# The opening's gathers released one by one in a recommender's recurrent kernel

## Chip, cores, metric

One core of a Trainium2 chip. The metric is device time in microseconds, the median of three runs.

## The reference

A batch of 512 users, each with 50 recent items, one candidate and one user id. A GRU runs over the 50 gathered embeddings (width 128), an attention network scores each of its states against the candidate, a second recurrence (an attention-weighted GRU) runs over the states with these scores, and a small network with two batch normalizations gives one number for each user:

```python
u_e = user_emb[user_features[:, 0]]
c_e = cand_emb[candidate_features[:, 0]]
r_e = recent_emb[t][recent_features[:, t]]            # for each t of 50
r, z = sigmoid(i_r + h_r), sigmoid(i_z + h_z)         # GRU step
n = tanh(i_n + r * h_n);  h_new = (1 - z) * n + z * h
unit = concat([hs, c, hs - c, hs * c]);  att = three layers on unit
u = att * u;  h_new = (1 - u) * h + u * h_hat         # second recurrence
z1 = prelu(bn(concat([u_e, c_e, h_final]) @ dnn_W1 + dnn_b1))
out = prelu(bn(z1 @ dnn_W2 + dnn_b2)) @ dnn_W3 + dnn_b3
```

## The kernel before

States and inputs lie with the 128 features on partitions and the 512 users in the columns of one bank. The program is written by hand, one instruction stream for each engine, tied by semaphores. A step t has the GRU step t, and LAG = 5 steps behind it the second recurrence of step t - 5. So steps 0 to 4 are the **opening** (GRU alone), steps 5 to 49 are steady, steps 50 to 54 close. Steps 6 to 37 stand in a hardware loop of RING = 8 steps; the rest is unrolled. Below, state k is the h that step k writes, and h_ready has the value k + 1 once it is written; z_ready has k + 1 once z of step k is.

The embeddings of step k come by **gather k**: four indirect DMAs of 128 rows, issued by POOL (line 301), into rows[k % 8]; AHEAD = 4 steps before they are used. TensorE turns them (turn_x, line 661, x(k) below) into ps_x as soon as all four have landed, ACT and VectorE split the turned x into two parts (lines 371, 496), and three matmuls for each gate use them. TensorE runs its list in order: opening_step k (line 716) does the matmuls of state k - 1 with the r, n and z weights (lines 722 to 724), the input matmuls of step k + 1, in step 2 the turn of the candidate rows, then turn_x of x(k + 2). In step 4 attention_1 (line 695) for states 0 to 3 stands behind the z matmul; it waits for four products hc = h * cand_t. ACT's list in an opening step: r (390), z (405), n (410), the split of x(k + 2) (371), h_hi (427). VectorE's: rhn (520), n_pre (528), zh (540), in step 4 att_v1 (550), which waits for attention_1, then zn (554), h (571), x_lo (496), h_lo (580). VectorE makes hc(0) and hc(1) in step 3 (lines 543, 583).

POOL's list before the change (line 313 on): gather 0, gathers 1 to 3, the candidate's four gathers (gather_fixed, line 306), then steps. Step k of the opening waits at line 330 for an h_ready that has nothing to say before step 4 (value 1 there), issues gather k + 4 (lines 338 and 360), and in step 3 places the indices of gathers 8 to 11 (line 327), makes hc(2) and hc(3) (line 357) and then issues gather 7. Step 4 issues the first quarter of gather 8, makes hc(0) of the next group after attention_1, and issues the rest. From step 5 on POOL makes zh (335), su (345) and hc (357) between gathers. SP loads the weights and, for each group of four steps, stores the scores and spreads them over the partitions; it is not touched.

Of the kernel before, what the change touches and what calls it, by code (L numbers as in the profile page):

```python
# [29 lines left out]
G = P // A  # L30
LAG = 5
FIRST = LAG + 1
RING = 8
AHEAD = 4
# [15 lines left out]
def recommender(nc, recent_idx, user_idx, cand_idx, user_emb, cand_emb, recent_emb,  # L50
# [7 lines left out]
    with ExitStack() as ctx:  # L58
# [119 lines left out]
        r_ready, z_ready, n_ready = map(sem, ("r_ready", "z_ready", "n_ready"))  # L178
        rhn_ready, n_pre_ready, zh_ready, zn_ready = map(sem, ("rhn_ready", "n_pre_ready", "zh_ready", "zn_ready"))
        h_ready, h_hi_ready, h_lo_ready, hc_ready = map(sem, ("h_ready", "h_hi_ready", "h_lo_ready", "hc_ready"))  # L180
# [18 lines left out]
        def exists(i, k):  # L199

            return 0 <= RING * i + k < T if isinstance(i, int) else True

        def count(eng, semaphore, value):

            if not isinstance(value, int) or value > 0:
                eng.wait_ge(semaphore, value)
# [5 lines left out]
        def group(i, k):  # L212
            return (RING // G) * i + k // G

        def opening(i, k):

            return isinstance(i, int) and RING * i + k < LAG

        def pieces(gru):

            if gru:
                return ((slice(0, B), ps_a, ps_a),)
            return (HALVES[0], ps_a, ps_nh), (HALVES[1], ps_z, ps_nx)
# [7 lines left out]
        def run(eng, step):  # L232

            for k in range(FIRST):
                step(0, k)
            with eng.Fori(0, LOOPS) as i:
                for k in range(FIRST, FIRST + RING):
                    step(i, k)
            for k in range(FIRST, T + LAG - RING * LOOPS):
                step(LOOPS, k)  # L240
# [37 lines left out]
        @block.gpsimd  # L278
        def _(pool):
            nc.gpsimd.iota(idx_off[:], pattern=[[CANDS, T + 2], [0, NC]], base=0,  # L280
                           channel_multiplier=0).then_inc(offsets_made, 1)
            nc.gpsimd.memset(identity[:], 0.0).then_inc(identity_step, 1)
            pool.wait_ge(identity_step, 1)
            nc.gpsimd.affine_select(out=identity[:], in_=identity[:], compare_op=ALU.not_equal, fill=1.0,
                                    base=0, pattern=[[-1, P]], channel_multiplier=1).then_inc(identity_step, 1)

            def place_indices(i, k):

                half = (k // AHEAD) % 2
                if not (isinstance(i, int) and RING * i + k < 2 * AHEAD):  # L290

                    last = k - AHEAD - 1
                    pool.wait_ge(gathered[last % RING], 16 * NC * (i + last // RING + 1))
                nc.gpsimd.tensor_copy(idx_now[:, half], idx_all[:, bass.ds(RING * i + k, AHEAD), :])\
                    .then_inc(idx_copied, 1)

            def gather(i, k, chunks=range(NC)):

                for c in chunks:  # L300
                    nc.gpsimd.indirect_dma_start(  # L301
                        rows[:, k % RING, c, :], None, recent_emb,
                        bass.IndirectOffsetOnAxis(ap=idx_now[:, (k // AHEAD) % 2, k % AHEAD, c:c + 1], axis=0))\
                        .then_inc(gathered[k % RING], 16)

            def gather_fixed(f, table):

                for c in range(NC):
                    nc.gpsimd.indirect_dma_start(
                        fix_rows[:, f, c, :], None, table,  # L310
                        bass.IndirectOffsetOnAxis(ap=fix_idx[:, f, c:c + 1], axis=0)).then_inc(fix_gathered[f], 16)

            pool.wait_ge(idx_ready, 1)
            place_indices(0, 0)
            pool.wait_ge(idx_copied, 1)
            gather(0, 0)
            pool.wait_ge(idx_ready, 3)
            place_indices(0, AHEAD)
            pool.wait_ge(idx_copied, 2)
            for k in range(1, AHEAD):  # L320
                gather(0, k)
            gather_fixed(1, cand_emb)

            def step(i, k):
                t = RING * i + k
                if (k + 1) % AHEAD == 0 and exists(i, k + 1 + AHEAD):
                    place_indices(i, k + 1 + AHEAD)
                    pool.wait_ge(idx_copied, (RING // AHEAD) * i + (k + 1) // AHEAD + 2)
                if opening(i, k):
                    count(pool, h_ready, t + AHEAD - RING + 1)  # L330
                elif exists(i, k):

                    pool.wait_ge(z_ready, t + 1)
                    count(pool, h_ready, t)
                    nc.gpsimd.tensor_tensor(zh[:], z[:], h[:, (k - 1) % RING, :], ALU.mult).then_inc(zh_ready, 1)  # L335
                first_group = opening(i, k) and k == G - 1
                if exists(i, k + AHEAD) and not first_group:
                    gather(i, k + AHEAD, (0,))
                if exists(i, k - LAG):

                    s = t - LAG
                    cols = pieces(exists(i, k))[-1][0]
                    pool.wait_ge(spread[(k - LAG) % G], 16 * group(i, k - LAG) + 16)
                    pool.wait_ge(au_ready, s + 1)
                    nc.gpsimd.tensor_tensor(su[:, cols], au[:, cols],  # L345
                                            score_all[:, ((k - LAG) // G) % 2, (k - LAG) % G, cols],
                                            ALU.mult).then_inc(su_ready, 1)

                if exists(i, k) and not (opening(i, k) and k < G - 1):  # L350
                    if first_group:
                        pool.wait_ge(fix_copied, 1)
                    if k % G == 0:
                        pool.wait_ge(att1_done, group(i, k))
                    for j in range(2 if first_group else k, k + 1):
                        pool.wait_ge(h_ready, t - k + j + 1)
                        nc.gpsimd.tensor_tensor(hc[:, j % G, :], h[:, j % RING, :], cand_t[:], ALU.mult)\  # L357
                            .then_inc(hc_ready, 1)
                if exists(i, k + AHEAD):
                    gather(i, k + AHEAD, range(NC) if first_group else (1, 2, 3))  # L360
                if isinstance(i, int) and t == T - AHEAD:
                    gather_fixed(0, user_emb)

            run(pool, step)

        @block.scalar
        def _(act):
# [13 lines left out]
            def step(i, k):  # L381
# [31 lines left out]
                if aug:  # L413
                    for p, (cols, reset, _) in enumerate(pieces(gru)):
                        act.wait_ge(ar_done, aug_count(s, p))
                        nc.scalar.activation(ar[:, cols], reset[:, cols], ACT.Sigmoid, bias=col(AUG_R)).then_inc(ar_ready, 1)  # L416
# [16 lines left out]
                if aug:  # L433
                    for p, (cols, _, candidate) in enumerate(pieces(gru)):
                        act.wait_ge(ah_done, aug_count(s, p))
                        nc.scalar.activation(hhat[:, cols], candidate[:, cols], ACT.Tanh, bias=col(AUG_H))\  # L436
                            .then_inc(hhat_ready, 1)
# [7 lines left out]
        def _(dve):  # L445
# [65 lines left out]
            def step(i, k):  # L511
# [50 lines left out]
                if aug:  # L562
                    old = ah[:, (k - LAG - 1) % 2, :]
                    for p, (cols, _, _) in enumerate(pieces(gru)):
                        dve.wait_ge(ar_ready, aug_count(s, p))
                        count(dve, ah_ready, aug_count(s - 1))
                        nc.vector.tensor_tensor(rh[:, cols], ar[:, cols], old[:, cols], ALU.mult).then_inc(rh_ready, 1)  # L567
# [358 lines left out]
```

## Time and profile before

| what | us |
|---|---|
| median of three runs (lowest, highest) | 638.31 (637.98, 639.34) |
| span of the profiled execution, first to last instruction | 650.6 |
| VectorE busy in the span | 573.9 (88%) |
| TensorE busy | 554.0 (85%) |
| GpSimd (POOL) busy | 444.5 (68%) |
| ScalarE (ACT) busy | 319.4 (49%) |

Of the profiled execution no time of its own is given beside its span; the median is of other executions of the same program, without the profile. In the rows, PE is TensorE's matmul, DVE VectorE, POOL GpSimd; "idle" is time in which the engine stood before that instruction, and the releaser is what ended it; "remote" or "another core or an unknown queue" is a releaser that the profile could not name. A row with xN merges N like instructions.

### The profile page before, as it was taken

To read this page: it belongs to the slowest core of one execution; us is meant where nothing else is said; L and a number is where in the kernel's file an instruction comes from. 1 tells how busy PE (TensorE), PEld (TensorE's weight loads), DVE (VectorE), ACT (ScalarE), POOL (GpSimd) and SP (SyncE) were. 2 spreads that over 40 slices of the span, in tenths; PEclk is the share of its full clock that TensorE was granted. 3 is DMA by queue.
4 is the path that set the end of the run, shared out by engine and by line. 5 is a ranking of instruction groups with operands and counts; after the bars stand their busy time and mean duration, and the time that the engine had idled before them with its cause. 6 is when DMAs were issued, how large, how long until landed. Compare 5 with 4: busy or idle time off the path is not lost.

```text
span 650.6 us, 7492 instructions
## 1 busy us (share of the span) xinstructions
PE 554.0 (85%) x2320; PEld 370.4 (57%) x2320; DVE 573.9 (88%) x777; ACT 319.4 (49%) x501; POOL 444.5 (68%) x371
## 2 busy tenths in 40 slices
PE   4457888989988988989889989889899899888983
PEld 2224466656665665665665656656666666655670
DVE  6326799999999999999999999999999989989566
ACT  1214555644654654555555555556546545535441
POOL 6760788687787787787886886886877868734010
PEclk9857999999999999999999999999999989989995
DMA  5310321212322310321311412323112112201000
GB/s 104 56 44 2 37 81 30 84 22 29 82 25 23 81 28 20 89 24 17 92 20 21 93 21 29 79 28 71 33 30 81 26 22 81 26 4 66 32 3 0
DMA packets 15740, 28.27 MB, mean 43 GB/s; under 512 B 5302, under 2 KB 5815, under 8 KB 15724
## 3 DMA queue, kind: packets, MB, share of 16 engines
q0 software_dynamic: 6656, 13.64, 14.7%
q1 hardware_dynamic: 9068, 14.44, 6.8%
q8 instruction: 7, 0.11, 0.1%
q14 instruction: 9, 0.07, 0.0%
HBM read 27.96 MB, written 0.11 MB: 43 GB/s over the span
## 4 chain that ended last, share of the span: by engine, by line
DVE 51%; PE 19%; issue 14%; ACT 9%; another core or an unknown queue 4%; DMA 1%; POOL 0%; DVEq 0%; ACTq 0%
DVE h_lo L580 10%; DVE h L571 8%; DVE ah_lo L531 6%; DVE zn L554 4%; DVE rh L567 4%; DVE rhn L520 3%; DVE keep L611 3%; DVE take L614 3%; ACT h_hi L427 3%; ACT ar L416 2%; DVE rh_lo L576 2%; ACT rh_hi L423 2%; PE ps_att L714 2%; DVE x_lo L496 2%
## 5 line engine op out<-in xcount | busy, mean ns | idle before, releaser
L301 POOL DMA_INDIRECT rows<-recent_emb,idx_now x200 | 218.5, 1092 | 49.0 <-issue 42.5
L345 POOL TENSOR_TENSOR su<-au,score_all 128x512 f32<-128x512 f32 (+1 forms) x50 | 71.7, 1434 | 68.9 <-ACT au L419 66.1
L357 POOL TENSOR_TENSOR hc<-h,cand_t 128x512 f32<-128x512 f32 x48 | 78.9, 1644 | 35.7 <-DVE h L571 19.7
L335 POOL TENSOR_TENSOR zh<-z,h 128x512 f32<-128x512 f32 x45 | 64.0, 1423 | 31.1 <-ACT z L405 27.4
L580 DVE TENSOR_TENSOR h_lo<-h,h_hi 128x512 fp32r<-128x512 f32 x50 | 76.5, 1529 | 5.1 <-ACT h_hi L427 4.7
L571 DVE TENSOR_TENSOR h<-zh,zn 128x512 f32<-128x512 f32 x50 | 67.3, 1345 | 0.4
L416 ACT ACTIVATE ar<-ps_a,sm 128x512 f32<-128x512 f32 (+1 forms) x50 | 33.4, 667 | 64.2 <-PE ps_a L777 53.8
L405 ACT ACTIVATE z<-ps_z,bias_z 128x512 f32<-128x512 f32 x50 | 34.5, 689 | 55.7 <-PE ps_z L669 45.0
L390 ACT ACTIVATE r<-ps_r,bias_r 128x512 f32<-128x512 f32 x50 | 34.4, 688 | 46.2 <-PE ps_r L755 40.5
L576 DVE TENSOR_TENSOR rh_lo<-rh,rh_hi 128x512 fp32r<-128x512 f32 x45 | 50.6, 1124 | 2.0
L436 ACT ACTIVATE hhat<-ps_a,sm 128x512 f32<-128x512 f32 x45 | 30.9, 687 | 40.6 <-PE ps_a L792 40.6
L554 DVE SCALAR_TENSOR_TENSOR zn<-z,n 128x512 f32<-128x512 f32 x50 | 49.6, 991 | 1.4 <-ACT n L410 1.4
L496 DVE TENSOR_TENSOR x_lo<-ps_x,x_hi 128x512 fp32r<-128x512 f32 x50 | 34.1, 683 | 18.7 <-ACT x_hi L371 12.6
L792 PE MATMUL ps_a<-rh_lo,w_hi 128*128 128x512 f32 x45 | 22.3, 496 | 31.2 <-DVE rh_lo L576 31.2
L427 ACT ACTIVATE h_hi<-h 128x512 fp32r<-128x512 f32 x50 | 31.5, 631 | 35.2 <-DVE h L571 32.4
L520 DVE SCALAR_TENSOR_TENSOR rhn<-ps_nh,sm,r 128x512 f32<-128x512 f32 x50 | 37.3, 747 | 10.9 <-issue 8.5
L531 DVE TENSOR_TENSOR ah_lo<-ah,ah_hi 128x512 fp32r<-128x512 f32 x44 | 46.4, 1054 | 0.0
L567 DVE TENSOR_TENSOR rh<-ar,ah 128x512 f32<-128x512 f32 (+1 forms) x55 | 36.1, 658 | 10.8 <-ACT ar L416 10.1
L371 ACT ACTIVATE x_hi<-ps_x 128x512 fp32r<-128x512 f32 x50 | 29.3, 586 | 33.2 <-PE ps_x L658 17.6
L667 PE MATMUL ps_a<-h_hi,w_hi 128*128 128x512 f32 (+1 forms) x95 | 42.7, 450 | 0.1
L410 ACT ACTIVATE n<-n_pre,sm 128x512 f32<-128x512 f32 x50 | 36.0, 720 | 10.5 <-issue 7.6
L618 DVE TENSOR_TENSOR ah<-take,keep 128x512 f32<-128x512 f32 (+1 forms) x55 | 34.9, 642 | 4.7
(194 smaller groups left out, 1470.8 us busy)
## 6 DMA issues: line engine op xcount, KB each, us to landing
score_all<-score_dram SPq DMA_DIRECT2D x50, 256.0 KB, 4.0
rows<-recent_emb,idx_now POOLq DMA_INDIRECT x200
w<-weights SPq DMA_DIRECT2D x1, 576.0 KB
w<-weights SPq DMA_DIRECT2D x2, 192.0 KB, 2.8
score_dram<-score SPq DMA_DIRECT2D x13, 8.0 KB
idx_raw<-recent_idx SPq DMA_DIRECT2D x1, 100.0 KB, 2.0
w<-att_w SPq DMA_DIRECT2D x1, 64.0 KB
w_diag<-att_w SPq DMA_DIRECT2D x4, 4.0 KB
```

Of the source, the lines that this page charges most:

```text
L301: nc.gpsimd.indirect_dma_start(rows[:, k % RING, c, :], None, recent_emb, bass.IndirectOffsetOnAxis(ap=idx_now[:, (k // AHEAD) % 2, k % AH ...
L335: nc.gpsimd.tensor_tensor(zh[:], z[:], h[:, (k - 1) % RING, :], ALU.mult).then_inc(zh_ready, 1)
L345: nc.gpsimd.tensor_tensor(su[:, cols], au[:, cols], score_all[:, ((k - LAG) // G) % 2, (k - LAG) % G, cols], ALU.mult).then_inc(su_ready, 1)
L357: nc.gpsimd.tensor_tensor(hc[:, j % G, :], h[:, j % RING, :], cand_t[:], ALU.mult)\
L427: nc.scalar.activation(h_hi[:, k % RING, :], h[:, k % RING, :], ACT.Copy).then_inc(h_hi_ready, 1)
L520: nc.vector.scalar_tensor_tensor(out=rhn[:], in0=ps_nh[:], scalar=col(HH_N), in1=r[:], op0=ALU.add, op1=ALU.mult).then_inc(rhn_ready, 1)
L531: nc.vector.tensor_tensor(ah_lo[:], last_aug, ah_hi[:].bitcast(fp32), ALU.subtract)\
L554: nc.vector.scalar_tensor_tensor(out=zn[:], in0=z[:], scalar=1.0, in1=n[:], op0=ALU.subtract, op1=ALU.mult).then_inc(zn_ready, 1)
L567: nc.vector.tensor_tensor(rh[:, cols], ar[:, cols], old[:, cols], ALU.mult).then_inc(rh_ready, 1)
L571: nc.vector.tensor_tensor(h[:, slot, :], zh[:], zn[:], ALU.subtract).then_inc(h_ready, 1)
L576: nc.vector.tensor_tensor(rh_lo[:], rh[:], rh_hi[:].bitcast(fp32), ALU.subtract).then_inc(rh_lo_ready, 1)
L580: nc.vector.tensor_tensor(h_lo[:, slot, :], h[:, slot, :], h_hi[:, slot, :].bitcast(fp32), ALU.subtract).then_inc(h_lo_ready, 1)
```

## The change

In the opening, POOL's gathers are no longer issued in one row. Gather 3 is issued after a wait for z of step 0, the candidate's gathers after z of step 1 (at the start of POOL's step 0), gather 4 after state 1, gather 5 after state 2, gather 6 after state 3. POOL's steps 3 and 4 wait for states 3 and 4 at their start. Nothing else changes: the same gathers, in the same order on POOL's list, and the same products. (Ahead of gather 0 and between gathers 0 and 2 nothing is changed.)

```diff
--- before.py
+++ after.py
@@ -317,9 +317,10 @@
             pool.wait_ge(idx_ready, 3)
             place_indices(0, AHEAD)
             pool.wait_ge(idx_copied, 2)
-            for k in range(1, AHEAD):
+            for k in range(1, AHEAD - 1):
                 gather(0, k)
-            gather_fixed(1, cand_emb)
+            pool.wait_ge(z_ready, 1)
+            gather(0, AHEAD - 1)
 
             def step(i, k):
                 t = RING * i + k
@@ -327,7 +328,11 @@
                     place_indices(i, k + 1 + AHEAD)
                     pool.wait_ge(idx_copied, (RING // AHEAD) * i + (k + 1) // AHEAD + 2)
                 if opening(i, k):
-                    count(pool, h_ready, t + AHEAD - RING + 1)
+
+                    if k == 0:
+                        pool.wait_ge(z_ready, 2)
+                        gather_fixed(1, cand_emb)
+                    pool.wait_ge(h_ready, k + 2 if k < G - 1 else k + 1)
                 elif exists(i, k):
 
                     pool.wait_ge(z_ready, t + 1)
```

## Rows read from the trace of the kernel before

**Rows 1.** The page: its first line, and of part 4 the shares by engine.

```profile
span 650.6 us, 7492 instructions
...
DVE 51%; PE 19%; issue 14%; ACT 9%; another core or an unknown queue 4%; DMA 1%; POOL 0%; DVEq 0%; ACTq 0%
```

**Rows 2.** Timeline, steps 0 to 2: start us, length us, engine, operation [idle <-releaser].

```profile
16.98 0.69 ACT L405 ACTIVATE z<-ps_z,bias_z 128x512 f32<-128x512 f32 x1
...
22.90 0.60 PE L658 MATMUL ps_x<-identity,rows 128*128 128x128 f32 x4
...
23.34 1.02 PE L722 MATMUL ps_r<-h,w 128*128 128x512 f32 x2
...
25.05 1.02 PE L724 MATMUL ps_z<-h,w 128*128 128x512 f32 x2
...
27.94 0.60 ACT L371 ACTIVATE x_hi<-ps_x 128x512 fp32r<-128x512 f32 x1 [7.58 <-remote]
...
32.18 0.69 ACT L390 ACTIVATE r<-ps_r,bias_r 128x512 f32<-128x512 f32 x1 [3.12 <-remote]
...
41.98 0.69 ACT L405 ACTIVATE z<-ps_z,bias_z 128x512 f32<-128x512 f32 x1 [9.11 <-remote]
...
49.80 0.60 ACT L371 ACTIVATE x_hi<-ps_x 128x512 fp32r<-128x512 f32 x1 [6.53 <-remote]
...
50.81 0.68 ACT L390 ACTIVATE r<-ps_r,bias_r 128x512 f32<-128x512 f32 x1
```

**Rows 3.** Timeline, POOL alone, opening.

```profile
10.27 0.97 POOL L301 DMA_INDIRECT rows<-recent_emb,idx_now  x1 [0.27 <-POOL idx_now L294]
...
20.29 0.94 POOL L301 DMA_INDIRECT rows<-recent_emb,idx_now  x1 [0.30 <-issue]
...
34.04 0.94 POOL L301 DMA_INDIRECT rows<-recent_emb,idx_now  x1 [0.30 <-issue]
...
44.51 1.10 POOL L301 DMA_INDIRECT rows<-recent_emb,idx_now  x1 [0.30 <-issue]
...
65.21 1.28 POOL L357 TENSOR_TENSOR hc<-h,cand_t 128x512 f32<-128x512 f32 x1 [2.63 <-DVE h L571]
...
66.64 1.29 POOL L301 DMA_INDIRECT rows<-recent_emb,idx_now  x1
```

**Rows 4.** Timeline, states and first matmuls of steps 1 to 4.

```profile
44.10 0.69 DVE L571 TENSOR_TENSOR h<-zh,zn 128x512 f32<-128x512 f32 x1
...
55.17 0.69 DVE L571 TENSOR_TENSOR h<-zh,zn 128x512 f32<-128x512 f32 x1
...
58.14 1.81 PE L722 MATMUL ps_r<-h,w 128*128 128x512 f32 x2
...
64.44 0.69 DVE L571 TENSOR_TENSOR h<-zh,zn 128x512 f32<-128x512 f32 x1
...
65.18 1.12 PE L722 MATMUL ps_r<-h,w 128*128 128x512 f32 x2
...
67.96 1.06 PE L703 MATMUL ps_att<-h,w_hs 128*32 128x512 f32 x8
...
72.64 0.68 DVE L571 TENSOR_TENSOR h<-zh,zn 128x512 f32<-128x512 f32 x1
```

**Rows 5.** Timeline, last issue of gather 1 and the turn that waits for it.

```profile
14.05 0.94 POOL L301 DMA_INDIRECT rows<-recent_emb,idx_now  x1 [0.30 <-issue]
...
18.46 0.66 PE L658 MATMUL ps_x<-identity,rows 128*128 128x128 f32 x4 [0.82 <-DMA rows<-recent_emb,idx_now]
```

**Rows 6.** Windows: stretch, length, busy by engine, clock granted, DMA share, GB/s.

```profile
30.00:46.00 16.00, 6.43 (x15) 3.97 (x16) 3.44 (x5) 1.98 (x3) 12.18 (x13) 0.50 0.23 52
...
46.60:47.00 0.40, 0.40 (x2) 0.16 (x2) 0.00 (x0) 0.00 (x0) 0.00 (x0) 1.00 0.02 0
```

**Rows 7.** Timeline, step 5: POOL's zh and VectorE's h that reads it.

```profile
79.92 1.30 POOL L335 TENSOR_TENSOR zh<-z,h 128x512 f32<-128x512 f32 x1 [1.24 <-ACT z L405]
...
82.58 0.68 DVE L571 TENSOR_TENSOR h<-zh,zn 128x512 f32<-128x512 f32 x1
```

## The prediction

> **What bounds the kernel now.** I read the page first: the span, and the chain that ended last [rows 1]. The chain is VectorE for half its length, and 4% of it (26 us) is put down to "another core or an unknown queue". On one core nobody else exists, so that is the thing to find. In the timeline it is four waits of ACT for "remote", 7.58 + 3.12 + 9.11 + 6.53 us, all before 50 us [rows 2]; the view of waits after 75 us has none. The change touches this stretch alone; what follows runs in a steady beat that it leaves alone.
>
> The timeline says what "remote" is. TensorE's turn of x(2) started at 22.90 and ends in the record at 23.50; ACT, with nothing else to do, takes it at 27.94. The r matmul of step 1 (23.34, ends 24.36) is taken at 32.18, the z matmul (25.05, ends 26.07) at 41.98; in step 2 the turn of x(3) is taken at 49.80, and r follows it at 50.81 without a wait [rows 2]. So TensorE's finished work reaches its readers 4 to 16 us late, in order, from 23.5 to 49.8 us and never again. What goes on at the time: POOL issues gathers from 10.27 to 45.61, 28 in a row at 1.25 us each [rows 3]. Lateness begins about 13 us into the row and ends 4.2 us after the last gather. The row of five gathers that starts at 66.64 has none. Gathers in a row are the suspect, and the change breaks the row.
>
> **But is it in the time?** The span is 650.6 us [rows 1], the median in the table 638.31. A timed run has to cover the same work, so at least 12.3 us of this profiled execution is missing from the timed runs (1.9%), more if anything lies around the span. The late completions are the one stretch that a time could lose as a block. The Trainium skill (Runtime: NRT & Kernel Launch, "The ~15µs preamble/postamble breakdown") puts 9 to 15 us of barriers and resets around a kernel; by it, as an estimate, the timed span would be 623 to 629 us, 21 to 27 below the profile's, about what the late completions cost. No row shows that block. So I work out both cases, with the lateness in the timed runs and without.
>
> **Before, without the lateness.** A step runs from its r matmul to its state in 6.3 us: step 3 took 58.14 to 65.13, 7.0 us, with an r matmul of 1.81 us instead of step 4's 1.12 [rows 4]. Step 1 starts its r matmul at 23.34 [rows 2]: state 1 at 29.6, state 2 at 36.0. Step 3 follows the turn of x(4), which needs gather 4: its last issue ends at 34.98 [rows 3]. From issue to landing is bounded by two rows: 1.0 us (last issue ends 45.61, transfers are over by 46.6) and 3.5 us (gather 1's issue ends 14.99, the turn that the DMA releases starts at 18.46) [rows 5, 6]. So the r matmul of step 3 starts at 36.6 to 39.1 and state 3 stands at 42.9 to 45.4. Attention_1 in step 4 starts 2.8 us after state 3 (65.13 to 67.96) if POOL has the two products hc(2), hc(3); but POOL is in its gathers until 45.61, then copies indices (0.2) and needs 2 x 1.28, with issue gaps 48.5 [rows 3, 4]. State 4 comes 5.4 us after attention_1 starts (67.96 to 73.32), because v1 (line 550) waits for it and stands ahead of zn and h on VectorE [rows 4]: **53.9**. In the trace it is 73.32, so the lateness costs 19.4 us in this execution.
>
> **After, without the lateness, part by part.**
> - The gate z_ready 1 ahead of gather 3: z of step 0 ends at 17.67 [rows 2], gather 3's turn comes at 20.29 [rows 3]. It costs nothing; the first 16 gathers stay in a row, until 25.00 (20.29 + 4 x 1.25, less the 0.30 gap).
> - The candidate gathers move behind z_ready 2, z of step 1. z ends 2.1 us before its state (42.67 to 44.79 [rows 2, 4]): 27.5 instead of 25.3. Gather 4 waits for state 1 (29.6), which passes while the four candidate gathers issue. Eight issues then end at 27.6 + 7 x 1.25 + 0.94 = 37.3, not 34.98; landed 38.3 to 40.8. Behind them on POOL is nothing yet, but TensorE's in-order turn of x(4) waits: r matmul of step 3 at 38.9 to 41.4, state 3 at 45.2 to 47.7, 2.3 us later than before.
> - Gather 5 waits for state 2 (36.0), already there; it ends at 42.3 and lands before TensorE wants it.
> - Gather 6 waits for state 3, and behind it in POOL's queue stand the index copy, hc(2) and hc(3), for which attention_1 waits. Four gathers 4.7, copy and gaps 0.7, two products 2.6: attention_1 starts 8.0 us after state 3 instead of 2.8, at 53.2 to 55.7; state 4 at 58.6 to 61.1.
> - Gather 7 follows hc(3) as before; gather 8 waits for state 4 and with hc(4) keeps POOL 6.8 us after it. Before, POOL's zh of step 5 began 6.6 us after state 4 and ended 1.37 us ahead of its reader (79.92 + 1.30 to 82.58 [rows 7]). Hidden.
> - The SP queue carries no gather and waits on POOL only for later su. The number of DMAs is the same.
>
> Sum: 58.6 to 61.1 against 53.9, **4.7 to 7.2 us slower**; I take 6.0, the middle, as the landing bounds lie equally far. TensorE's idle 5 us before attention_1 may cost more: after it idled from 26.07 the granted clock was 0.50 from 30 to 46 us [rows 6], the lower of its two levels (1.2 of 2.4 GHz). That is bounded by 0 and about 1.5 us (twice the 0.7 that the r matmul of step 3 lost). Nothing after step 5 gives it back, since the chain there is mostly VectorE's own work [rows 1]. 638.31 + 6.0 = **644.3**, with 641.5 to 648 as this case's own range.
>
> **Rivals.** *Faster: the lateness is in the timed runs and the gates end it.* The first 16 gathers end at 25.00, so step 1 still starts late; by the end of the row, completions flow 4.2 us after the last issue: r of step 1 at 29.2, z ends 1.3 us later (its 0.69 behind r's 0.69), state 1 at 34.3 (in step 2 ACT's r at 50.81, state at 55.86 [rows 2, 4]). The same chain as above from there: gather 4 issued by 40.3, state 3 at 48.2 to 50.7, state 4 at 61.6 to 64.1 against 73.32: 9.2 to 11.7 us faster, 628. If candidate, 4 and 5 (12 in a row) bring lateness back once by 4.4 us, 632. For it: the lateness starts and ends with the gathers; 1.9% could be a general slowness of a profiled run. Against it: the 12.3 us, and three timed runs within 0.2%, which is steady for a contention of 20 us. It decides at 7 us: with more lateness than that in a timed run before, the change wins. If all of the 12.3 us came out of the 19.4, 7.1 would be left, which is the turning point, and less if anything lies around the span.
>
> *No change:* some 6 to 9 us of lateness in the timed runs, eaten by the late products; 637 to 640.
>
> *The change does not do what it says:* the first gate is open when it is reached and the row up to 25.00 stays, so the first lateness (23.50) stays in the profile. That is inside both cases.
>
> **How the numbers follow.** Forecast (no or little lateness in the timed runs) 0.56, faster rival 0.34, no change 0.10. A measurement of this kernel can tell about 0.2% (1.3 us). The range holds the forecast's own range and the rival down to 627.5: 627.5 to 648.
>
> **What would show it.** In the changed profile the "remote" waits shrink from 26 us to at most 10, the candidate gathers start right after z of step 1, and the span falls by about 10 us to 640 even if the time rises: the profile runs in the rival's case. POOL's hc(3) ends about 8 us after state 3 and TensorE's attention_1 waits for it. A median below 635 makes me wrong about where the lateness lives; one over 650 means that the clock or a second wait costs more than the rows say.

## The result, and the profile after

The changed kernel takes 645.48 us (median of four runs, 644.46 to 646.55) against 638.14 of the kernel before (four runs, the three of the table and one more): a ratio of 1.0114, with an interval of 1.0088 to 1.0139. The forecast was 644.3 us, slower. The profiled execution took 646.23 us for a span of 644.4, so 1.8 us lie around a span. The profile first shown of the kernel before, with a span of 650.6 [rows 1], would by that have read 652.4, 13 us above the longest of the four timed runs (639.34).

The page of the kernel after, the span and the shares of the chain that ended last:

```profile
span 644.4 us, 7493 instructions
...
DVE 52%; PE 19%; issue 15%; ACT 8%; POOL 4%; DMA 1%; DVEq 0%; POOLq 0%
```

The "unknown queue" of [rows 1] is gone. POOL, which had 0% of the chain there, has 4%. Neither is a mark of the change: a second profile of the kernel before (below) has no such queue either, and 5% for POOL. The span fell by 6 us while the time rose by 7; the forecast had the span fall by about 10. The timeline of the kernel after (lines behind 330 stand five lower than before, so 576 is the state, 727 the r matmul, 708 attention_1):

```profile
26.65 1.28 POOL L309 DMA_INDIRECT fix_rows<-cand_emb,fix_idx  x1 [0.80 <-ACT z L410]
...
28.08 0.69 DVE L576 TENSOR_TENSOR h<-zh,zn 128x512 f32<-128x512 f32 x1
...
36.84 0.95 POOL L301 DMA_INDIRECT rows<-recent_emb,idx_now  x1 [0.30 <-issue]
...
39.52 1.00 PE L663 MATMUL ps_x<-identity,rows 128*128 128x128 f32 x4 [4.08 <-DMA rows<-recent_emb,idx_now]
...
40.31 1.92 PE L727 MATMUL ps_r<-h,w 128*128 128x512 f32 x2
...
47.18 0.69 DVE L576 TENSOR_TENSOR h<-zh,zn 128x512 f32<-128x512 f32 x1
...
48.14 0.94 POOL L301 DMA_INDIRECT rows<-recent_emb,idx_now  x1 [4.85 <-DVE h L576]
...
53.36 2.48 POOL L362 TENSOR_TENSOR hc<-h,cand_t 128x512 f32<-128x512 f32 x2
...
55.89 1.94 PE L708 MATMUL ps_att<-h,w_hs 128*32 128x512 f32 x8 [5.13 <-POOL hc L362]
...
57.60 1.93 PE L710 MATMUL ps_att<-hc,w 128*32 128x512 f32 x8
...
61.93 0.68 DVE L576 TENSOR_TENSOR h<-zh,zn 128x512 f32<-128x512 f32 x1
```

The candidate's gathers start behind z of step 1 (26.65). Gather 4's last issue ends at 37.79, and TensorE, through with the candidate's turn, stands 4.08 us until its rows land (39.52). State 3 is written at 47.87 and only then gather 6 starts (48.14); the products hc(2) and hc(3) come behind it (53.36 to 55.84), and attention_1 starts 8.0 us after state 3, as forecast. The view of waits up to 75 us (us in total, times, longest) has both:

```profile
PE ps_x L663 <- DMA rows<-recent_emb,idx_now: 6.8, 4, 4.1
...
PE ps_att L708 <- POOL hc L362: 5.1, 1, 5.1
```

No row of that view says "remote". One thing was not priced right. The r matmul of step 3 took 1.92 us and attention_1's two halves 1.94 and 1.93, and the windows say why (length; busy time of TensorE, its weight loads, VectorE, ACT and POOL; granted clock, DMA share, GB/s):

```profile
39.50:43.00 3.50, 3.48 (x8) 1.95 (x9) 1.29 (x2) 1.85 (x4) 2.89 (x3) 0.52 0.23 56
...
53.00:60.00 7.00, 4.11 (x17) 1.10 (x18) 0.47 (x2) 0.23 (x1) 5.85 (x8) 0.52 0.17 26
```

TensorE stood for 4.1 us, then for 5.1, and behind each stretch its granted clock is 0.52 on average over the window: most of both windows passed at 1.2 instead of 2.4 GHz.

### The profile page after: what moved, and what is told of

Its sections match the earlier page's. It is cut to its first block, busy times and chain, and to the rows that moved or that the text cites. A ratio compares the mean times of both kernels' runs of the same rounds, so it can differ in the third digit from the quotient of the medians.

```text
span 644.4 us, 7493 instructions
## 1 busy us (share of the span) xinstructions
PE 554.1 (86%) x2320; PEld 369.1 (57%) x2320; DVE 576.4 (89%) x777; ACT 319.7 (50%) x501; POOL 447.9 (70%) x371
## 4 chain that ended last, share of the span: by engine, by line
DVE 52%; PE 19%; issue 15%; ACT 8%; POOL 4%; DMA 1%; DVEq 0%; POOLq 0%
DVE h_lo L585 10%; DVE h L576 7%; DVE ah_lo L536 6%; DVE zn L559 4%; DVE keep L616 4%; DVE rh L572 4%; DVE take L619 3%; DVE rhn L525 3%; POOL rows L301 3%; ACT ar L421 3%; DVE rh_lo L581 2%; ACT h_hi L432 2%; ACT rh_hi L428 2%; PE ps_att L719 2%; DVE x_lo L501 2%
## 5 line engine op out<-in xcount | busy, mean ns | idle before, releaser
L350 POOL TENSOR_TENSOR su<-au,score_all 128x512 f32<-128x512 f32 (+1 forms) x50 | 73.3, 1466 | 70.2 <-ACT au L424 66.8
L576 DVE TENSOR_TENSOR h<-zh,zn 128x512 f32<-128x512 f32 x50 | 65.7, 1315 | 0.4
L536 DVE TENSOR_TENSOR ah_lo<-ah,ah_hi 128x512 fp32r<-128x512 f32 x44 | 48.7, 1106 | 0.0
L415 ACT ACTIVATE n<-n_pre,sm 128x512 f32<-128x512 f32 x50 | 36.0, 721 | 11.8 <-DVE n_pre L533 11.6
```

Of the source, the lines that this page charges most:

```text
L350: nc.gpsimd.tensor_tensor(su[:, cols], au[:, cols], score_all[:, ((k - LAG) // G) % 2, (k - LAG) % G, cols], ALU.mult).then_inc(su_ready, 1)
L536: nc.vector.tensor_tensor(ah_lo[:], last_aug, ah_hi[:].bitcast(fp32), ALU.subtract)\
L576: nc.vector.tensor_tensor(h[:, slot, :], zh[:], zn[:], ALU.subtract).then_inc(h_ready, 1)
```

## The experiments

All ratios are against runs of the kernel before on the same chip. Rival theories: A, the lateness belonged to one execution and the change adds two waits; B, the lateness is in the timed runs and the cost is somewhere else.

**before_again**: the kernel before, no edit.

> The kernel before, unchanged, profiled once more. Theory A (the late completions of TensorE belong to the one execution profiled first, not to the timed runs): no 'remote' waits, span about 636 us, state 3 at 43 to 45 us, attention_1 starts at about 48.5 us because POOL makes hc(2) and hc(3) only when its row of gathers is over, state 4 at about 54 us. Theory B (the lateness is part of this kernel, in every execution): span 650 us, 26 us of 'remote' waits, state 4 at about 73 us.

Measured: 636.82 us, ratio 0.9997 (0.9974 to 1.0021). Its page, span and shares of the chain:

```profile
span 637.3 us, 7492 instructions
...
DVE 53%; PE 18%; issue 15%; ACT 8%; POOL 5%; DMA 1%; DVEq 0%
```

Its view of waits up to 75 us (us in total, times, longest):

```profile
PE ps_x L658 <- DMA rows<-recent_emb,idx_now: 4.9, 3, 1.8
...
PE ps_att L703 <- POOL hc L357: 2.3, 1, 2.3
```

Its timeline (571 is the state, 722 the r matmul, 703 and 705 attention_1's two halves):

```profile
25.11 0.60 ACT L371 ACTIVATE x_hi<-ps_x 128x512 fp32r<-128x512 f32 x1 [4.75 <-PE ps_x L658]
...
30.07 0.69 DVE L571 TENSOR_TENSOR h<-zh,zn 128x512 f32<-128x512 f32 x1
...
38.55 0.63 PE L658 MATMUL ps_x<-identity,rows 128*128 128x128 f32 x4 [1.81 <-DMA rows<-recent_emb,idx_now]
...
39.01 1.02 PE L722 MATMUL ps_r<-h,w 128*128 128x512 f32 x2
...
44.51 0.69 DVE L571 TENSOR_TENSOR h<-zh,zn 128x512 f32<-128x512 f32 x1
...
47.57 2.82 POOL L357 TENSOR_TENSOR hc<-h,cand_t 128x512 f32<-128x512 f32 x2
...
50.44 1.07 PE L703 MATMUL ps_att<-h,w_hs 128*32 128x512 f32 x8 [2.34 <-POOL hc L357]
...
51.32 1.04 PE L705 MATMUL ps_att<-hc,w 128*32 128x512 f32 x8
...
54.76 0.68 DVE L571 TENSOR_TENSOR h<-zh,zn 128x512 f32<-128x512 f32 x1
```

No "remote": ACT takes x(2) at 25.11, right behind the turn, though POOL's row of gathers goes on as in [rows 3]. State 3 is there at 45.20, attention_1 waits for POOL's products until 50.44, state 4 is written at 55.44; 53.9 was forecast. Theory A's 48.5 us for attention_1 was 1.9 too early: POOL's row of gathers ended at 47.28, not at 45.6. Theory B falls. Of 85 timed executions of the kernel before in this study the slowest took 641.67 us, with a span of 639.9; the one with the late completions had a span of 650.6. State 1 comes 2.0 us later here than in the kernel after (30.76 and 28.77). State 0 to state 1 makes up 1.6 of it, 8.3 us against 6.7, with a granted clock of 0.57 on average in this stretch:

```profile
21.00:25.00 4.00, 4.00 (x14) 3.18 (x13) 1.37 (x3) 0.00 (x0) 3.09 (x4) 0.57 0.29 41
```

Set out from state 1 to leave that aside, the two profiles read, in us:

| stretch | before_again | after | difference |
|---|---|---|---|
| state 1 to the r matmul of step 3 (x(4) landed) | 8.25 | 11.54 | 3.3 |
| to state 3 | 6.19 | 7.56 | 1.4 |
| to attention_1 (products made) | 5.24 | 8.02 | 2.8 |
| to state 4 | 5.00 | 6.72 | 1.7 |
| sum | 24.68 | 33.84 | 9.2 |

6.1 us are the stretches with the two waits, 3.1 us those behind them, at the lower clock (that the clock is what makes these longer is tested by warm). Less the 2.0 us by which state 1 came earlier, 7.2 are left at state 4, and the spans differ by 7.1: from state 4 to the end it is 581.9 and 581.8 us.

**g6_free** and **cand_free** undo one wait each.

```diff
# g6_free, against the kernel after
-                    pool.wait_ge(h_ready, k + 2 if k < G - 1 else k + 1)
+                    pool.wait_ge(h_ready, k + 2 if k < G - 2 else k + 1)
```

> The changed kernel, gather 6 no longer waits for state 3 but, like gather 5, for state 2; so POOL can be through with it before state 3. Theory A: attention_1 no longer waits 8 us behind state 3; POOL ends gather 6 at about 48.3, hc(3) at 51.1, attention_1 starts there instead of at 55.9: 4.8 us faster than the change, about 640.5 us. Theory B (what costs is the rest of the gates or something after step 4): 645 us, within 1 us of the change.

```diff
# cand_free, against the kernel after
             gather(0, AHEAD - 1)
+            gather_fixed(1, cand_emb)
...
-                    if k == 0:
-                        pool.wait_ge(z_ready, 2)
-                        gather_fixed(1, cand_emb)
-                    pool.wait_ge(h_ready, k + 2 if k < G - 1 else k + 1)
+                    if k > 0:
+                        pool.wait_ge(h_ready, k + 2 if k < G - 1 else k + 1)
```

> The changed kernel with the candidate's gathers and gather 4 issued without a wait, as before; gathers 5 and 6 keep theirs. Theory A: gather 4 lands about 3.5 us earlier, so TensorE's wait for x(4) of 4.1 us in step 2 is below 1 us and state 3 comes at 43.5 to 44.5 instead of 47.9; the 8 us from state 3 to attention_1 stay, so attention_1 starts at about 52 instead of 55.9: about 641.5 us. Theory B (the candidate's gate costs nothing): 645 us. If both single removals give 4 to 5 us and the whole change costs only 7.3, the two waits overlap through POOL's own row of gathers.

Measured: g6_free 640.84 us, 1.0054 (1.0029 to 1.0078); cand_free 642.05 us, 1.0075 (1.0050 to 1.0101). Both times are as theory A had them within 1 us; the places in the timeline are less so. Timeline of g6_free:

```profile
48.41 0.69 DVE L576 TENSOR_TENSOR h<-zh,zn 128x512 f32<-128x512 f32 x1
...
53.75 1.06 PE L708 MATMUL ps_att<-h,w_hs 128*32 128x512 f32 x8 [1.75 <-DVE hc L588]
```

Timeline of cand_free:

```profile
37.41 1.09 PE L662 MATMUL ps_x<-identity,rows 128*128 128x128 f32 x4 [2.54 <-DMA rows<-recent_emb,idx_now]
...
44.98 0.69 DVE L575 TENSOR_TENSOR h<-zh,zn 128x512 f32<-128x512 f32 x1
...
53.71 1.94 PE L707 MATMUL ps_att<-h,w_hs 128*32 128x512 f32 x8 [5.14 <-POOL hc L361]
```

In g6_free attention_1 starts 4.65 us after state 3 instead of 8.0, and now VectorE's product hc(1) comes last, not POOL's. It starts at 53.75, not at the 51.1 expected, because state 3 itself came 1.2 us later than in the kernel after. In cand_free the wait for x(4) is 2.5 us instead of 4.1, where below 1 was expected, and state 3 comes at 45.67 (47.87 after; 43.5 to 44.5 expected); the 8.0 us to attention_1 stay. Against the change's 1.0114, on another chip, the gate of gather 6 is worth 0.0060 or 3.8 us and that of the candidate 0.0039 or 2.5.

**both_free** takes both edits.

> The changed kernel with both costs undone: candidate and gather 4 issued without a wait, gather 6 behind state 2 only. Left of the change are the gate of gather 3, that of gather 5 and the waits of POOL's steps 3 and 4. Theory A (the two waits are the whole cost): within 1.5 us of the kernel before, 636 to 639 us, attention_1 starts at 50 to 51 us as in the second profile of the kernel before. Rival (the remaining gates cost as well): 640 us or more.

Measured: 640.58 us, ratio 1.0037 (1.0012 to 1.0061) against a before of 638.67 on that chip. Timeline of both_free:

```profile
50.24 1.06 PE L707 MATMUL ps_att<-h,w_hs 128*32 128x512 f32 x8 [1.02 <-DVE hc L587]
...
56.09 0.95 POOL L301 DMA_INDIRECT rows<-recent_emb,idx_now  x1 [1.11 <-DVE h L575]
```

Attention_1 started at 50.24 as theory A had it, but the time lies where the rival had it, above 640: 0.8 to 3.9 us over the kernel before. So the two waits are most of the cost (0.0077 of 0.0114), not shown to be all. The trace shows no price of the gates that stay: POOL issues its gathers with gaps of 0.31 us at most until hc(2) and hc(3), so the gates of gathers 3 and 5 and of its step 3 stop nothing. Only that of step 4 makes it wait, 1.11 us, and hc(4) still ends earlier than in before_again (58.34, 59.01). But this execution took 638.22 us, 2.4 less than the median, so where the rest goes stays open.

**warm** and **warm_2** (the same kernel twice) test the clock's part. The nine matmuls add work and leave what is computed alone.

```diff
# against the kernel after
+            def keep_warm(times):
+                for _ in range(times):
+                    mm(ps_a[:], w[:, W_HN, :], h[:, RING - 1, :], start=True, stop=True)
...
                     turn(fix_rows[:, 1], ps_att, fix_turned)
+                    keep_warm(4)
...
                 if k == G:
+                    keep_warm(5)
                     attention_1(i, k - 1)
```

> The changed kernel with nine idle matmuls on TensorE, into a bank that nothing reads: four ahead of the turn of x(4) in step 2, five ahead of attention_1 in step 4. All waits of the change stay. Theory A (about 3 us of the opening's loss are matmuls at the lower clock after TensorE's idle stretches): the granted clock stays at 1.0 from 30 to 65 us, the r matmul of step 3 takes 1.1 instead of 1.9 us, attention_1 to state 4 takes 5.0 instead of 6.7: 641.5 to 643 us. Rival (the waits alone are the cost, the clock hides behind them): 645 us, no change.

> The changed kernel, unchanged, beside the two below on the same chip. 1.1% over the kernel before. Its opening again: TensorE waits some 4 us for x(4), attention_1 starts 8.0 us after state 3, the granted clock falls to 0.50 around 40 and around 53 to 60 us.

> The changed kernel with the nine idle matmuls, once more, beside the change on the same chip. In its first profile state 1 to state 4 took 30.4 us against 33.8 of the change, but the median was only 1.2 us lower, with four runs and another chip. Theory A (the lower clock costs about 3 us in most executions): 2 to 3.5 us under the change of this call. Rival (it costs that only in some executions): 0 to 1.5 us under it.

Measured: warm 644.29 us, 1.0099 (1.0069 to 1.0130), between its two expectations. On another chip after_again took 646.46 us, 1.0154 (1.0123 to 1.0185), and warm_2 beside it 643.47, 1.0093 (1.0065 to 1.0120). Windows of after_again (columns as above):

```profile
39.50:43.00 3.50, 3.37 (x7) 1.91 (x8) 1.29 (x2) 1.66 (x3) 2.80 (x3) 0.50 0.19 56
...
53.00:60.00 7.00, 2.69 (x16) 0.59 (x16) 1.38 (x3) 0.72 (x1) 5.85 (x8) 0.71 0.14 28
```

The opening of the kernel after comes again there: TensorE waits 3.4 us for x(4), attention_1 starts 8.0 us after state 3 (57.31), and its first half takes 1.94 us. The two stretches behind the waits are 4.3 us longer than in before_again (8.77 and 6.72 us against 6.19 and 5.00). Windows of warm_2:

```profile
39.50:43.00 3.50, 3.48 (x12) 1.64 (x11) 0.67 (x2) 1.30 (x3) 2.71 (x3) 1.00 0.20 60
...
53.00:60.00 7.00, 5.83 (x31) 2.54 (x29) 2.25 (x4) 0.05 (x1) 5.98 (x6) 1.00 0.19 28
```

Timeline of warm_2:

```profile
41.50 1.02 PE L732 MATMUL ps_r<-h,w 128*128 128x512 f32 x2
...
47.00 0.69 DVE L576 TENSOR_TENSOR h<-zh,zn 128x512 f32<-128x512 f32 x1
...
55.72 1.07 PE L708 MATMUL ps_att<-h,w_hs 128*32 128x512 f32 x8 [0.84 <-POOL hc L362]
...
60.05 0.69 DVE L576 TENSOR_TENSOR h<-zh,zn 128x512 f32<-128x512 f32 x1
```

The clock stays at 1.00, the r matmul takes 1.02 us and state 3 comes 6.19 us after its start, as in before_again; attention_1 to state 4 takes 5.0 us. Attention_1 still starts 8.0 us after state 3 (47.69): the waits stay, the clock's part goes. Beside the change on one chip that is 3.0 us between the medians; across chips warm showed 1.2 and alone would have told little. Taken from the intervals of the ratios, the clock's part is 1 to 6.5 us on the one chip and 0 to 3.5 across chips; the profile's 3.1 lies within both.

**hc_first**, run twice, and **swap_hc** look for a kernel better than both, by shortening what the change made longer.

```diff
# hc_first, against the kernel before: POOL, behind hc(2) and hc(3)
+                if first_group:
+                    gather(i, k + AHEAD - 1, (2, 3))
                 if exists(i, k + AHEAD):
-                    gather(i, k + AHEAD, range(NC) if first_group else (1, 2, 3))
+                    if opening(i, k) and k == G - 2:
+                        gather(i, k + AHEAD, (1,))
+                    else:
+                        gather(i, k + AHEAD, range(NC) if first_group else (1, 2, 3))
```

> The kernel before with the last two quarters of gather 6 moved behind hc(2) and hc(3); no new wait. Theory A: POOL reaches hc(2) at about 43.3 instead of 45.8, hc(3) ends at about 46, attention_1 starts 2.5 us earlier; 0.5 us of it lost again at zh of step 5: about 636 us, 2 us faster than before. Theory B (products are not what attention_1 waits for in timed runs): 638 us.

> The kernel before with the last half of gather 6 behind hc(2) and hc(3), once more: in its first runs the opening was 3.0 us shorter from state 1 to state 4 but the median 1.2 us longer than before. Theory A (products are on the path, the first medians were scatter): 635 us, 2 us under before. Rival (what attention_1 gains is given back after state 4): 637 to 639 us; then the stretch from state 4 to the end, 581.9 us in the second profile of the kernel before, is 2 to 3 us longer here.

Measured: 638.31 us, 1.0024 (1.0001 to 1.0046), then 638.67, 1.0003 (0.9983 to 1.0022). Both missed my 2 us. Timeline of hc_first:

```profile
48.38 1.06 PE L708 MATMUL ps_att<-h,w_hs 128*32 128x512 f32 x8 [0.67 <-DVE hc L588]
```

In that execution state 1 came late (32.38), TensorE did not wait for x(4), attention_1 started at 48.38 and state 4 stood at 54.02, 1.4 us before that of before_again. It took 634.60 us, the shortest of its twelve. Timeline of hc_first_2:

```profile
37.91 0.63 PE L663 MATMUL ps_x<-identity,rows 128*128 128x128 f32 x4 [2.56 <-DMA rows<-recent_emb,idx_now]
...
46.66 0.69 DVE L576 TENSOR_TENSOR h<-zh,zn 128x512 f32<-128x512 f32 x1
...
50.18 1.06 PE L708 MATMUL ps_att<-h,w_hs 128*32 128x512 f32 x8
```

A window of hc_first_2:

```profile
39.00:43.00 4.00, 4.00 (x6) 1.53 (x6) 2.60 (x4) 2.02 (x5) 3.06 (x4) 0.60 0.21 52
```

The products are no longer waited for (attention_1 2.8 us after state 3), but here state 1 came early (29.34), TensorE stood 2.56 us for x(4), the clock fell to 0.60 and state 3 came at 47.35. Attention_1 starts at 50.18 against 50.44: in this execution the gain was taken by the wait ahead of it. The rival's own number, a longer rest of the kernel, is not seen: from state 4 to the end it is 581.9 us (578.8 in hc_first).

```diff
# swap_hc, against hc_first: POOL, ACT, TensorE (where a line has moved, "..." stands also for the place that it left)
+            gather(0, AHEAD)
             gather_fixed(1, cand_emb)
...
                     nc.scalar.activation(z[:], ps_z[:], ACT.Sigmoid, bias=bias_z[:]).then_inc(z_ready, 1)
+                if opening(i, k) and k == G - 1:
+                    act.wait_ge(fix_turned, 1)
+                    nc.scalar.activation(cand_t[:], ps_att[:], ACT.Copy).then_inc(fix_copied, 1)
...
                 if k == G - 1:
...
+                    pe.wait_ge(fix_gathered[1], 16 * NC)
+                    turn(fix_rows[:, 1], ps_att, fix_turned)
...
-                if k == G - 2:
-                    pe.wait_ge(fix_gathered[1], 16 * NC)
-                    turn(fix_rows[:, 1], ps_att, fix_turned)
+                if k == G - 1:
...
```

> The kernel before with gather 4 ahead of the candidate's gathers (the candidate's turn goes to step 3, behind z, and its matmul behind the input gates), and the last half of gather 6 behind hc(2) and hc(3). Both waits that the change made longer are made shorter than before. Theory A (x(4) and the products are what holds the opening up): TensorE does not wait for x(4) in step 2, attention_1 starts at 47.5 to 48 us, state 4 at 52 to 53 instead of 55.4: 2 to 3 us under the kernel before. Rival (something else holds it up, as the products moved alone gave nothing): within 1 us of it.

Measured: 638.65 us, 1.0004 (0.9982 to 1.0026). TensorE did not wait for x(4), state 3 came at 42.38, 2.8 us earlier than in before_again. Then (timeline of swap_hc):

```profile
43.45 0.63 PE L665 MATMUL ps_x<-identity,rows 128*128 128x128 f32 x4 [0.90 <-DMA rows<-recent_emb,idx_now]
...
46.48 1.74 DVE L590 TENSOR_TENSOR hc<-h,cand_t 128x512 f32<-128x512 f32 x1
...
48.28 1.06 PE L710 MATMUL ps_att<-h,w_hs 128*32 128x512 f32 x8 [1.62 <-DVE hc L590]
...
53.18 0.68 DVE L578 TENSOR_TENSOR h<-zh,zn 128x512 f32<-128x512 f32 x1
```

x(5) is waited for next (0.90), VectorE's product hc(1) beside POOL's takes 1.74 us where it took 0.68 without, and attention_1 waits for it. State 4 came at 53.86, 1.6 us earlier than in before_again (52 to 53 was expected), but the stretch behind it took 583.2 us instead of 581.9, and no gain in the median can be told: the rival's case. No run here beats the kernel before.

## Why the prediction was right

**Whose time the lateness was.** The step that decided the sign was to read 650.6 against 638.31 and to leave 19.4 us of the profile out of the sum. before_again shows it: no "remote" wait, state 4 at 55.4 where the text worked out 53.9. Between the two profiles of the kernel before, state 4 differs by 17.9 us, where 19.4 was worked out. The faster rival and the case of no change fall with it. The Trainium skill (Runtime: NRT & Kernel Launch, "The ~15µs preamble/postamble breakdown") would have 9 to 15 us around the kernel; here time less span is 1.8 us, so no such stretch lies between these two, and the measurement decides. The estimate made from it, timed spans of 623 to 629, was too low: before_again's is 637.3.

**The two waits.** x(4): 2.3 us forecast, 3.3 measured from state 1. Products: 8.0 us from state 3 to attention_1 forecast and 8.0 measured; before, 5.2 measured where the forecast had 3.1 to 5.6. The first came out 1.0 larger than forecast, the difference of the second (2.8) near the low end of its 2.4 to 4.9; together they are 6.1 against the 6.0 in the sum. cand_free and g6_free show that each is real.

**The clock** was the term sized too small: 0 to 1.5 us, left out of the sum; 3.1 in the profile, 4.3 in that of after_again, and 3.0 between the medians of after_again and warm_2. It stayed hidden in the spans because state 1 of the kernel after came 2.0 us earlier in its profile than in before_again.

**The total** was met in part by luck. State 4 stood at 62.6 us where 58.6 to 61.1 was forecast, late by the clock; but before_again's stood 1.5 us behind its own 53.9 too, because POOL's row of gathers ended 1.7 us later than worked out. The two misses cancel in part. The cost was 7.3 us (5.6 to 8.9) at first and 9.8 (7.8 to 11.8) in after_again, against the 6.0 of the sum.

**Hidden items.** The first gate cost nothing visible (gather 3 issues without a gap). zh of step 5 waited for ACT's z, not for POOL's gathers, as said. State 5 came 12.6 us after state 4 (11.0 in before_again), but state 8 48.4 us after it (48.3): what step 5 lost was made good. both_free leaves it open whether the remaining gates are free.

**What remains open.** Why TensorE's completions came late in that one execution. The row of gathers is the same in before_again, without lateness, so the row alone does not make it; it did not come again in the later profiles.
## What to carry to other kernels

Hold the profile's span against the timed runs before pricing a stall in it: when the span is longer than the time, find the block that the timed runs can't contain, take it out of the sum, and profile the kernel once more. A gate put ahead of work on an in-order queue also delays everything behind it; here two products stood behind four gathers for which nobody was in a hurry. And a wait of TensorE can cost twice: here waits of 4.1 and 5.1 us were followed by matmuls at half the clock, 3.1 us more in the profile.

## What the runs showed that was not expected

Executions of one kernel differ by some 7 us (634.16 to 641.50 in 35 runs of the kernel before). A good part of that can lie behind the opening, whichever the kernel: from state 4 to the end the two profiles of the kernel before took 577.3 and 581.9 us, the two of the kernel after 581.8 and 577.3; why is not shown. The opening's clock is another part, and one kernel can have it both ways: from 20 to 30 us it was 0.64 in hc_first and 1.00 in hc_first_2. An earlier start of step 1 need not be kept: in hc_first_2 state 1 came 3.0 us earlier than in hc_first and state 4 1.5 us later, because TensorE waited for x(4), behind POOL's 1.25 us for each gather, and the clock fell behind that wait. VectorE's 512-column product took 1.74 us when it began during POOL's product (swap_hc) and 0.68 by itself (hc_first_2). In before_again it began 0.2 us ahead of POOL's and took 0.70; there POOL's two products took 2.82 us instead of 2.48.
